# Four reorderings in a four-layer graph network kernel: the first turn, the weights' split, the first part, the end by halves

**Profiler page.** One profiled execution on the slowest core, in us unless ns is written; L12 is line 12 of the kernel. 1 busy time (PEld: TensorE's weight loads), 2 busy tenths in 40 slices (PEclk: granted clock), 3 DMA queues, 4 the chain that ended last, 5 costly groups with the idle time before them and its releaser, 6 DMA issues.

```text
span 747.9 us, 9812 instructions
## 1 busy us (share of the span) xinstructions
PE 671.4 (90%) x3420; PEld 465.0 (62%) x3428; DVE 421.3 (56%) x961; ACT 337.2 (45%) x645; POOL 291.1 (39%) x268
## 2 busy tenths in 40 slices
PE   6878989878799799999999989979998989999992
PEld 2776766556567667533233267867776767678881
DVE  1665656777449841567787853213565756651175
ACT  1851234544376431565756633222446565454214
POOL 0270104565427800010424371013667676750046
PEclk9998999999989799999999998998999999999996
DMA  9020030000000045000100000000000000000013
GB/s 324 29 85 2 1 112 1 1 0 1 2 1 1 4 111 116 1 1 0 57 1 0 1 1 1 1 0 1 2 1 1 0 1 1 1 1 2 1 29 84
DMA packets 14931, 18.34 MB, mean 25 GB/s; under 512 B 10064, under 2 KB 10064, under 8 KB 14880
## 3 DMA queue, kind: packets, MB, share of 16 engines
q1 hardware_dynamic: 14368, 16.06, 7.5%
q10 hardware_dynamic: 512, 1.60, 0.6%
HBM read 11.37 MB, written 2.10 MB: 18 GB/s over the span
## 4 chain that ended last, share of the span: by engine, by line
PE 52%; DVE 8%; POOL 7%; ACT 3%; issue 2%; POOLq 0%; DVEq 0%
PE PS L1493 8%; PE PS L1382 7%; PE PS L1365 6%; PE PS L1506 4%; PE PS L1544 4%; PE PS L1535 4%; POOL LN_Y L163 3%; DVE arena L2116 2%; PE PS L182 2%; PE PS L1466 2%; PE PS L1459 2%; PE PS L189 2%; DVE LN_ST L140 2%; PE PS L1554 2%; PE PS L1244 1%
## 5 line engine op out<-in xcount | busy, mean ns | idle before, releaser
L2116 DVE SCALAR_TENSOR_TENSOR arena<-PS,WT,arena 128x256 f32<-128x256 f32 x160 | 77.4, 484 | 66.9 <-PE PS L1506 42.5
L1698 ACT ACTIVATE arena<-PS,spare 128x1024 f32<-128x1024 f32 x64 | 70.8, 1109 | 49.8 <-DVE spare L2053 49.7
L2053 DVE TENSOR_REDUCE spare<-PS 128x1 f32<-128x1024 f32 x64 | 75.6, 1219 | 23.9 <-PE PS L1365 23.7
L163 POOL TENSOR_TENSOR LN_Y<-LN_V,CN 128x16 f32<-128x16 f32 (+1 forms) x17 | 49.0, 2884 | 71.8 <-DVE LN_V L155 71.8
L1763 ACT ACTIVATE spare<-PS,WT 128x256 f32<-128x256 f32 x96 | 38.8, 472 | 71.3 <-DVE arena L2116 69.8
L1853 POOL TENSOR_TENSOR arena<-arena,spare 128x128 f32<-128x128 f32 x32 | 13.9, 433 | 134.6 <-DVE spare L2059 124.0
L1493 PE MATMUL PS<-WH,KH 128*128 128x512 f32 x128 | 54.2, 423 | 10.5 <-POOL KL L1896 10.0
L1382 PE MATMUL PS<-arena 128*64 128x512 f32 x256 | 62.0, 605 | 1.4 <-POOL arena L1853 1.4
L1493 PE MATMUL PS<-WH,KL 128*128 128x512 f32 x128 | 51.1, 399 | 0.0
L1493 PE MATMUL PS<-WL,KH 128*128 128x512 f32 x128 | 51.0, 398 | 0.0
L1365 PE MATMUL PS<-arena 64*128 64x512 f32 x192 | 48.2, 618 | 1.4 <-ACT arena L1698 1.4
(11 more groups left out here) (295 smaller groups left out, 1547.8 us busy)
## 6 DMA issues: line engine op xcount, KB each, us to landing
arena<-in_adj_tr SPq DMA_DIRECT2D x8, 512.0 KB, 5.8
arena<-in_x_tr SPq DMA_DIRECT2D x4, 512.0 KB, 7.8
arena<-in_x_nat SPq DMA_DIRECT2D x1, 2048.0 KB, 9.0
out<-arena SPq DMA_DIRECT2D x8, 256.0 KB, 3.4
arena<-arena SPq DMA_DIRECT2D x7, 256.0 KB, 2.8
arena<-arena SPq DMA_DIRECT2D x12, 128.0 KB, 2.3
spare<-in_w SPq DMA_DIRECT2D x2, 512.0 KB, 4.0
CN<-in_consts ACTq DMA_DIRECT2D x1, 507.0 KB, 9.1
```

Of the source, the lines that this page charges most:

```text
L163: pool.tensor_tensor(LN_Y[:, at:at + n], LN_V[:, at:at + n], CN[:, C_NEGH:C_NEGH + n], ALU.pow).then_inc(ln_rstd, 1)
L1698: act.activation(EF[2 * (i % RING) + par], banks("S", 2 * i + par).rearrange("p a c -> p (a c)"), ACT.Exp, bias=NMX[:, i, par:par + 1], ac ...
L2053: dve.tensor_reduce(NMX[:, i, par:par + 1], banks("S", 2 * i + par), AX.XY, ALU.max, negate=True).then_inc(max_ready, 1)
L2116: dve.scalar_tensor_tensor(acc, PS[:, four_banks(t, j), d * F:(d + 1) * F], WT[:, e:e + 1], acc, ALU.mult, ALU.add).then_inc(acc_step, 1)
```

**Old kernel.**

| what | value |
|---|---|
| median of 3 runs | 748.78 us (747.83 to 750.82) |
| the profiled execution: its own time, its span | 749.7 us, 747.9 us |
| TensorE matmul busy | 671.4 us, 90% |
| VectorE (DVE) busy | 421.3 us, 56% |
| ScalarE (ACT) busy | 337.2 us, 45% |
| GpSimd (POOL) busy | 291.1 us, 39% |
| mean granted TensorE clock | 0.957 |
| chain of waits, share of the span | PE 52%, DVE 8%, POOL 7%, ACT 3% |

**Task.**

```python
x = layernorm(x + L0(x, H, adj))   # hyperedge attention; industry = (adj / deg) @ (x @ W_ind)
x = layernorm(x + L1(x, adj))      # softmax attention, scores multiplied by adj
x = layernorm(x + L2(x, adj))      # below
x = layernorm(x + L3(x, adj))      # below

deg = jnp.maximum(adj.sum(-1), 1.0)[:, None]                  # in L0

# L2: three Chebyshev terms, and weights of each node's own
w = jnp.einsum('nd,dkio->nkio', embedding, weight)            # d = 16, k = 3
As = [I, A, 2.0 * (A @ A) - I]
x_g = jnp.einsum('knm,bmc->bnkc', A_stack, x)
out = jnp.einsum('bnki,nkio->bno', x_g, w) + b

# L3: two rounds
for i in range(2):
    h = jnp.einsum('mn,bnf->bmf', A, z)
    z = relu(jnp.einsum('bmf,fg->bmg', h, weights[i]))
```

**Modification.**

- In the first part, the last tile of the adjacency matrix is split right behind the others; the first XW tiles are split ahead of the work on `AG`; TensorE sums the degrees (all but the last tile) ahead of the test for a rest; and `kq` is formed behind the first `industry` tile.
- GpSimd splits the weights (WH, WL) behind the power of the last pair's norm and behind the low parts that follow it, no longer around it.
- The first tile is turned and its high part formed after the second of the eight second-order halves. KH and KL are laid out so that each lies over columns of AH that are done with by then; GpSimd waits for the sixth half before it writes KL.
- In L3, pairs 6 and 7 of the second round are taken by halves of the nodes, and the last pair's statistics, scales, power, scaling and stores too; ScalarE applies the norm of pair 1 between two copies.

```diff
@@ -450,7 +450,7 @@
                 split_adj(1)
                 turned_copy(3)
                 h_copy(7)
-                for t in range(2, 7):
+                for t in range(2, NT):
                     split_adj(t)
 
                 def industry_out(t):
@@ -459,7 +459,8 @@
                     act.activation(IND[:, t, :], PS[:, ind_bank(t), :], ACT.Copy, bias=1.0,
                                    scale=rdg[:, t:t + 1]).then_inc(ind_out, 1)
 
-                xw_high(0)
+                for t in range(3):
+                    xw_high(t)
                 act.wait_ge(agg_ready, 1)
                 act.wait_ge(rz_ready, 1)
                 for q in range(BP):
@@ -468,11 +469,10 @@
                         ins = act.activation(AG[r, q, :], PS[r, 2, q * P + 64 * par:q * P + 64 * par + 64],
                                              ACT.Copy, scale=rZ[r, q:q + 1])
                 ins.then_inc(agg_out, 1)
-                xw_high(1)
+                xw_high(3)
                 act.wait_ge(agg_out, 1)
                 act.activation(AEX[:, :, :], AG[:, :, :], ACT.Exp, bias=CN[:, C_M1:C_M1 + 1]).then_inc(aex_done, 1)
-                split_adj(7)
-                for t in range(2, NT):
+                for t in range(4, NT):
                     xw_high(t)
                 act.wait_ge(heT_ready, 1)
                 act.activation(HET[:, :, :], PS[:, 6, 0:2 * P].rearrange("p (a c) -> p a c", c=P),
@@ -591,6 +591,7 @@
                 dve.tensor_copy(PICK[32:48, :].rearrange("p (b e) -> p b e", e=E), spread(CN[32:48, C_ID + 32:C_ID + 32 + B], E)).then_inc(pick_ready, 1)
                 dve.tensor_copy(PICK[64:128, :].rearrange("p (q c) -> p q c", c=P),
                                 CN[64:128, C_ID2:C_ID2 + P].unsqueeze(1).broadcast_to([F, BP, P])).then_inc(pick_ready, 1)
+                dve.tensor_copy(ONR[:, :], ones).then_inc(one_ready, 1)
                 dve.wait_ge(hT_in, 16)
                 dve.tensor_scalar(TERMS[64:128, :], maskT, 0.0, OUT, ALU.is_le, ALU.mult).then_inc(mask_ready, 1)
                 for half in range(2):
@@ -634,24 +635,22 @@
                 def logits():
                     dve.tensor_scalar(LG[:, :, :], TS[:, :, B:2 * B], 0.0, None, ALU.min).then_inc(lg_ready, 1)
 
+                for t in range(3):
+                    xw_low(t)
+                rest_seen_in(5)
+                rest_seen_in(6)
                 dve.wait_ge(agg_out, 1)
                 link(dve.tensor_scalar(AGM[:, :, :], AG[:, :, :], -1.0, None, ALU.add))
-                xw_low(0)
-                xw_low(1)
+                xw_low(3)
                 dve.wait_ge(aex_done, 1)
                 link(dve.tensor_scalar(AEX[:, :, :], AEX[:, :, :], 1.0, -1.0, ALU.min, ALU.add))
                 dve.tensor_tensor(HE[:, :, :], AEX[:, :, :], AGM[:, :, :], ALU.max).then_inc(he_ready, 1)
-                for t in range(2, 5):
-                    xw_low(t)
-                rest_seen_in(5)
-                xw_low(5)
-                xw_low(6)
-                rest_seen_in(6)
-                xw_low(7)
+                xw_low(4)
                 rest_seen_in(7)
                 dve.wait_ge(rest_seen, NT)
                 dve.tensor_reduce(rest_max[:, NT:NT + 1], rest_max[:, 0:NT], AX.X, ALU.max).then_inc(rest_ready, 1)
-                dve.tensor_copy(ONR[:, :], ones).then_inc(one_ready, 1)
+                for t in range(5, NT):
+                    xw_low(t)
                 dve.wait_ge(rest_ready, 2)
                 dve.tensor_scalar(has_rest[:, :], PS[0:1, 3, 0:1], 0.0, None, ALU.is_gt).then_inc(rest_ready, 1)
                 dve.wait_ge(weights_in, 16)
@@ -865,15 +864,18 @@
                 for t in range(NT):
                     xw_tile(t)
 
+                pe.wait_ge(one_ready, 1)
+                pe.wait_ge(adjh_ready, NT)
+                for half in range(2):
+                    c = slice(half * HALF, (half + 1) * HALF)
+                    for m in range(NT - 1):
+                        pe.matmul(PS[:, half, :], ONR[:, :], ADJH[:, m, c], start=(m == 0), stop=False, skip_group_check=True)
                 pe.wait_ge(rest_ready, 1)
                 pe.matmul(PS[0:1, 3, 0:1], rest_max[:, NT:NT + 1], CN[:, C_ONE:C_ONE + 1], start=True, stop=True).then_inc(rest_ready, 1)
                 pe.wait_ge(rest_ready, 3)
                 rest = pe.value_load(has_rest[0:1, 0:1], min_val=0, max_val=1)
-                pe.wait_ge(one_ready, 1)
                 for half in range(2):
                     c = slice(half * HALF, (half + 1) * HALF)
-                    for m in range(NT - 1):
-                        pe.matmul(PS[:, half, :], ONR[:, :], ADJH[:, m, c], start=(m == 0), stop=False, skip_group_check=True)
                     with pe.If(rest > 0):
                         for m in range(NT):
                             pe.matmul(PS[:, half, :], ONR[:, :], ADJL[:, m, c], start=False, stop=False, skip_group_check=True)
@@ -884,9 +886,6 @@
                 for a in range(2):
                     ins = pe.transpose(PS[:, 6, tile(a)], HE[:, 2 * a:2 * a + 2, :].rearrange("p a f -> p (a f)"), ident)
                 ins.then_inc(heT_ready, 1)
-                pe.wait_ge(degT_ready, 1)
-                pe.matmul(PS[:, 5, P:P + NT], CN[:, C_BEFORE:C_BEFORE + P], degE[:, :], start=True, stop=True)
-                pe.matmul(PS[0:NT, 5, 2 * P:2 * P + 1], degE[:, :], CN[:, C_ONE:C_ONE + 1], start=True, stop=True).then_inc(kq_ready, 1)
 
                 def industry(t):
                     if t == 0:
@@ -899,6 +898,9 @@
                              lambda m: XWL[:, m, :]).then_inc(ind_ready, 1)
 
                 industry(0)
+                pe.wait_ge(degT_ready, 1)
+                pe.matmul(PS[:, 5, P:P + NT], CN[:, C_BEFORE:C_BEFORE + P], degE[:, :], start=True, stop=True)
+                pe.matmul(PS[0:NT, 5, 2 * P:2 * P + 1], degE[:, :], CN[:, C_ONE:C_ONE + 1], start=True, stop=True).then_inc(kq_ready, 1)
...
@@ -1107,8 +1109,8 @@
         GL = rounded("GL", SLOT, [P, BP, N])
         WH = rounded("WH", 2 * SLOT, [P, 2, D * F])
         WL = rounded("WL", 2 * SLOT + 2 * D * F, [P, 2, D * F])
-        KH = rounded("KH", 5 * SLOT, [P, 2, B, P])
-        KL = rounded("KL", 5 * SLOT + 2 * B * P, [P, 2, B, P])
+        KK = rounded("KK", 5 * SLOT, [P, B, 4, P])
+        KH, KL = (KK[:, :, 2 * i:2 * i + 2, :].rearrange("p b k c -> p k b c") for i in range(2))
         NH = rounded("NH", 0, [P, NT, BF])
         NL = rounded("NL", 6 * SLOT, [P, NT, BF])
         w_diff, wh_ready, wl_ready, x3_init = (sem(s) for s in ("w_diff", "wh_ready", "wl_ready", "x3_init"))
@@ -1207,17 +1209,23 @@
                     if q == 1:
                         sp.wait_ge(x4_doneP, 2)
                         sp.wait_ge(x4_doneA, NT)
-                    if q == 2:
-                        sp.wait_ge(x4_doneA, 3 * NT)
-                    if q == 3:
-                        sp.wait_ge(x4_doneP, 3)
-                        sp.wait_ge(x4_doneD, 2)
-
-                for b in range(B):
+
+                def half_out(q, half):
+                    c = slice(4 * half, 4 * half + 4)
+                    for b in range(2 * q, 2 * q + 2):
+                        sp.dma_start(out[b, half * HALF:(half + 1) * HALF, :].rearrange("(t p) f -> p t f", p=P),
+                                     X4[:, c, b * F:(b + 1) * F]).then_inc(stored, 16)
+
+                for b in range(B - 4):
                     if b % 2 == 0:
                         normalised(b // 2)
                     sp.dma_start(out[b].rearrange("(t p) f -> p t f", p=P), X4[:, :, b * F:(b + 1) * F]).then_inc(stored, 16)
-                sp.wait_ge(stored, 16 * B)
+                for half in range(2):
+                    sp.wait_ge(x4_doneA, (2 + half) * NT)
+                    half_out(BP - 2, half)
+                    sp.wait_ge(x4_doneD, 2 + half)
+                    half_out(BP - 1, half)
+                sp.wait_ge(stored, 16 * (B + 4))
 
             @block.tensor
             def _(pe):
@@ -1445,9 +1453,24 @@
                 for t in range(5, NT):
                     first_order(t, BP)
 
+                def units_free(u):
+                    if u >= 2:
+                        pe.wait_ge(sy_ready, DA * (u - 1))
+
+                def turn(t):
+                    at = turn_banks.start
+                    units_free(unit(t, 0) - 2 if t else 0)
+                    pe.wait_ge(xx_ready, 2 * t + 2)
+                    pe.wait_ge(o_out, BP)
+                    for b in range(B):
+                        ins = pe.transpose(PS[:, at + b // 4, tile(b % 4)], XX[:, b, :, :].rearrange("p k f -> p (k f)"), ident)
+                    ins.then_inc(kT_ready, 1)
+
                 for i in range(2 * BP):
                     q, c = i // 2, slice((i % 2) * HALF, (i % 2 + 1) * HALF)
                     acc = PS[:, 6 + i % 2, :]
+                    if i == 2:
+                        turn(0)
                     if i == 2 * BP - 2:
                         pe.wait_ge(a_h3, 1)
```

(144 more changed lines are left out.)

**Predicted.** The prediction took TensorE, busy 90% of the span, to bound the kernel. Its terms of 3.5, 3.5, 6.9 and 3.5 us sum to 17.4 us: 748.8 - 17.4 = 731.4 us, predicted as 731.5 us, range 726.5 to 738.

**After the run.** The kernel now needs 2.3% less time.

The whole change took 731.71 us (median of 4, 729.97 to 733.18) against 749.22 us before: ratio 0.9767, 95% interval 0.9750 to 0.9784, 17.5 us faster. The profiled execution has a span of 728.2 us (before 747.9), so the two traces differ by 19.7 us, 2.2 us more than the medians.

The account below looks back on a forecast made before the run.

Parts of the forecast that it names:

- first part: Degree sums ahead of the test for a rest: VectorE starts them some 3.5 us earlier, edge ordering follows; about 3.5 us.
- weights' split: Last pair's norm: with GpSimd's split behind it, VectorE's scalings and low parts speed up, TensorE waits less; about 3.5 us.
- turn: First node products: turning the first tile earlier removes a 4.6 us wait and 2.3 us of slow products; about 6.9 us.
- end: L3's tail: by halves, statistics and power get shorter and first stores start near 738; about 3.5 us.
- The other side: Rival: GpSimd and VectorE pace node products, split slows low parts, short powers cost like long; about 753 us; slower 0.02.
- The chain: At the first node products the chain is nearly all TensorE, so the turn's 6.9 us should be carried on.

**Why the prediction was right in its total and wrong in its terms.**

Forecast was 731.5 us; measured were 731.7 us. The total was met because the misses of the terms cancel, and that it was met to 0.2 us is luck. Each part was also put alone into the kernel before:

| part | forecast | alone, measured | in the two traces |
|---|---|---|---|
| first part | 3.5 | 4.8 | 3.9 |
| weights' split | 3.5 | 5.3 | 5.6 |
| turn | 6.9 | 3.7 | 7.2 |
| end | 3.5 | 3.5 | 3.4 |
| sum | 17.4 | 17.2 | 19.7, with 0.35 given back |

The main cause of the outcome: TensorE is busy for 90% of the span and sets the time, the change took away standing still and half-speed products at three places of its program and shortened the norm and the stores behind its last product, and the gains at these four places add up. Each part put in alone into the kernel before saved 3.5 to 5.3 us, 17.2 us together, and all four saved 17.5 us. None hides behind another: they lie one behind the other in time, and the stretches between them take the same time with and without the change (358.1 to 358.3 us from the first part to the first order, 149.3 to 149.7 us for most of the node products in seven of eight traces). The sum isn't exact: the three parts without the turn saved 12.4 us together and 13.6 us one by one, the turn 5.2 us in their company and 3.7 us alone, and all these differences are within the noise.

- **First part.** It was said that the sums of the adjacency matrix would be ready some 3.5 us earlier and that the ordering of the edges would move with them. That was right; the size was short. VectorE took the sums 5.6 us earlier. The new order also lengthened a wait ahead of a small product that needs VectorE's count, from 0.59 to 1.98 us, and in the trace of the whole change the clock fell behind it: eight products took 3.47 us in place of 2.14 us, and 1.6 us were lost again. In a trace with the first part alone the same wait stood there and the eight took 2.11 us, but that was the fastest of its four executions. In the median the part saved 4.8 us.
- **Weights' split.** It was said that VectorE's operations are slowed by GpSimd's splitting beside them, which was right: two scalings went from 4.21 to 1.29 us and two low parts from 3.44 to 1.29 us. The failed step is the size of what TensorE would gain: it counted the waits and little of the clock. The 16 products of that stretch took 7.05 us before (granted clock 0.50 from 449 to 455) and 4.1 us after (granted 1.00), 3.0 us less by the clock. Waits went from 1.48 and 1.59 us to one of 0.77 us, 2.3 us less, and some 0.3 us came further on: together the 5.6 us by which this stretch is shorter in the two traces. Three other kernels with the old split lost less to the clock there, and their stretch was only 4.3 us longer than with the new one. Forecast were 3.5 us, measured 5.3 us with this part alone.
- **Turn.** It was said that turning the first tile earlier removes a wait of 4.6 us and 2.3 us of slow products behind it, and that these 6.9 us "should be carried on" to the end because the chain there is nearly all TensorE. At its place the turn did bring this: the wait of 4.62 us is gone, and the first twelve node products take 2.72 us in place of 5.31 us. But the 2.3 us were the dear case: in four other traces with the same wait the slow products cost 1.7 us. And the step that failed most is that the gain is carried on. With the turn alone in the kernel before, only 3.7 us were left at the end. Three later waits for GpSimd's low part, of 1.8 to 2.1 us each, were there before and after; with the turn alone TensorE's clock fell behind all three (granted 0.67, 0.77 and 0.76 in windows of 5 us), and most of the node products took 5.0 us longer than before (154.3 against 149.3 us). Seven products of no use in each of these waits kept the clock at 1.00, and the gain rose from 3.7 to 6.3 us. In company with the other three parts the turn was worth 5.2 us: without it the change took 736.3 us.
- **End.** It was said that stores and the last norm by halves save 3.5 us, and that the stores held back until then would start near 738. Right: they start at 721.35 in a span that is 16.4 us ahead by then, so at 737.7 on the old scale. The last scaling of the last pair went from 743.0 to 723.7, which is 2.9 us more than those 16.4 us. Alone this part measured the 3.5 us that were forecast.
- **The other side.** It was said that GpSimd and VectorE might pace the node products and swallow the earlier start, and that the delayed split might slow VectorE's low parts. The second does happen (three of them went from 1.48 to 4.52 us) and costs nothing, as TensorE doesn't wait for them. The first doesn't: with TensorE kept busy in the three waits, the gain came through.
- **The chain.** "Nearly all TensorE" was misread. From the first node product to the first product of L3 the chain of waits runs for 93.5 of 154.6 us through TensorE and for the rest through the sums and the norm of the tiles on the other engines. The chain of the kernel before ahead of the first of the three later waits shows it; an earlier start was carried through all the same, as most of the node products took 149.3 to 149.7 us in seven of eight traces, whenever they began.

```profile
549.58 1.83 PE PS L1493 x8
551.42 0.77 DVE LN_ST L140 x6
...
561.46 2.33 POOL KL L1896
...
563.93 2.97 PE PS L1493 x12
```

What stays open: why the clock fell behind a stall of 1.8 us in one kernel and not behind one as long in another. The rows show only that it isn't the stall's length. Behind one and the same wait of 4.62 us all twelve products were slow in one trace and eight or nine in four. The Trainium skill (TensorE: Matmul & The Clock Gate, What's actually happening) calls the number of slow products at a kernel's start "run-variable"; behind waits inside the kernel the traces agree. The intervals of the single parts are 1.2 to 1.7 us wide to each side, so 3.7 against 5.2 us for the turn alone and in company is a hint and no more. How often the clock falls behind the three waits is not known: of each kernel one execution was traced.

**What to carry to other kernels.**

A stall of TensorE can have two prices, the wait and the products at half clock behind it; read both, and take the second as a range, since it came out at 1.7 and 2.3 us behind one and the same wait of 4.6 us, and at nothing or some 1.5 us behind a wait of 1.8 us. A gain made at one place can be given back at stalls further on that haven't changed: compare the time between two fixed products behind the change, and if it grew while the waits didn't, look at the granted clock, and fill a short wait with idle products to test it. Look also at which VectorE instructions GpSimd's bulk work runs beside, and move that work to where nobody waits for them. And don't size a part from one pair of traces: the clock alone moved single stretches by 1 to 5 us from one kernel to the next.

**What the runs showed that wasn't expected.**

- The times of one and the same program fall into groups with its clock. Of 17 executions of the kernel before, on two chips, the eight with a mean granted clock of 0.968 took 747.9 to 748.8 us, the seven with 0.957 took 749.0 to 749.9 us; the other two took 748.7 us (0.964) and 752.5 us (0.959). The two traces of before and after differ by 19.7 us where the medians differ by 17.5 us, partly so: the profiled kernel before had 0.957, and the profiled one after the highest clock of its four (0.972).
- TensorE's clock fell behind stalls of 1.8 to 2.1 us, three times in one execution, and held behind stalls as long in six other kernels.
- Beside GpSimd's split, VectorE's operations of two inputs took three times as long and more: 4.52 against 1.48 us for three of 128x384, 2.42 against 0.69 us for one of 128x512.
